# A transformer layer with routed experts: a third of the expert weights copied to bf16 in DRAM first, row gathers two tiles ahead, and the shared expert added by scatter

### What is the reference?

```python
x = L0_attn_x                                   # (4, 2048, 2048) float32
x = x + attn(layernorm(x), Wq, bq, Wk, bk, Wv, bv, Wo, bo)   # 16 heads of 128, causal
x = x + ffn(layernorm(x), ...)

def ffn(h):                                     # 16 experts, inner size 1024, top 4
    x = h.reshape(-1, 2048)
    scores = sigmoid(x @ gate_w.T)
    _, topk_idx = top_k(scores + expert_bias, 4)
    topk_w = take_along_axis(scores, topk_idx)
    topk_w = topk_w / sum(topk_w)
    combine = zeros(T, 16) with topk_w at topk_idx
    for each expert e:
        out += combine[:, e] * (silu(x @ w_gate[e].T) * (x @ w_up[e].T) @ w_down[e].T)
    return out + silu(x @ sw_gate.T) * (x @ sw_up.T) @ sw_down.T
```

### What was edited?

During attention, four of the twelve pieces of every expert (numbers 1, 4, 7 and 10) are copied from float32 to bf16, DRAM to DRAM, three copies behind each load of query weights and two behind each load of key weights. Their gathers then read the bf16 copy. The rows of tile t+1 are gathered ahead of the weights of tile t instead of behind them. The indices of the weights are computed earlier, and the first tile's weights are asked for as soon as they are there. The first residual sum is stored to the output itself; the shared expert's result goes to the `ybuf` buffers, evicted half by ScalarE and half by VectorE, and is added by an indirect scatter, as those of the experts are. Before, it was added to rows that were loaded again, and stored.

```diff
+EARLY = (1, 4, 7, 10)
+NB = len(EARLY)
...
+    d_wb = nc.dram_tensor("wt_bf", [NE * 128 * NB, 4096], BF16, kind="Internal").ap()
...
+                    def convert(n):
+
+                        nonlocal nconv
+                        for u in range(nconv, min(nconv + n, NE * NB)):
+                            pool.dma_start(out=wb_dst[u // NB, u % NB], in_=wt_src[u // NB, EARLY[u % NB]],
+                                           max_dma_last_dim=MDL).then_inc(s_conv, 16)
+                        nconv = min(nconv + n, NE * NB)
+
                     for h in range(2, NH):
                         pool.wait_ge(s_proj, head0[h - 2] + 2)
                         pool.dma_start(out=wqb[:], in_=d_wq[h], max_dma_last_dim=MDL).then_inc(s_wq, 16)
+                        convert(3)
                         pool.wait_ge(s_proj, head0[h - 2] + 6)
                         pool.dma_start(out=wkb[:], in_=d_wk[h], max_dma_last_dim=MDL).then_inc(s_wk, 16)
                         if h in (5, 9):
                             pool.wait_ge(s_proj, head0[h - 1])
                             pool.dma_start(out=wvb[:], in_=d_wv[h // 4 + 1], max_dma_last_dim=MDL).then_inc(s_wv, 16)
+                        else:
+                            convert(2)
...
                             sp.wait_ge(s_x1, 4 * (k + 1))
-                            sp.dma_start(out=d_x1[128 * k:128 * (k + 1), :],
+                            sp.dma_start(out=d_out[128 * k:128 * (k + 1), :],
                                          in_=x1[k % 2][:]).then_inc(s_x1st[k % 2], 16)
...
-                            sp.dma_start(out=xin[s % 2][:],
-                                         in_=d_x1[128 * s:128 * (s + 1), :]).then_inc(s_xin[s % 2], 16)
...
                         piece = NPC * ORDER[t - 1] + q
-                        pool.indirect_dma_start(
-                            ring[slot][:], None, d_wt[:],
-                            bass.IndirectOffsetOnAxis(ap=idx_w[:, piece:piece + 1], axis=0),
-                            bounds_check=last_w, oob_is_err=False).then_inc(s_ring[slot], 16)
+                        if q in EARLY:
+                            piece = NB * ORDER[t - 1] + EARLY.index(q)
+                            pool.indirect_dma_start(
+                                ring[slot][:], None, d_wb[:],
+                                bass.IndirectOffsetOnAxis(ap=idx_b[:, piece:piece + 1], axis=0),
+                                bounds_check=last_b, oob_is_err=False).then_inc(s_ring[slot], 16)
+                        else:
...
+                        rows = (idx_s[:, s:s + 1] if t == 0 else
+                                idx_x[:, CHUNK0[ORDER[t - 1]] + s:CHUNK0[ORDER[t - 1]] + s + 1])
...
+                    pool.wait_ge(s_conv, 16 * NE * NB)
+                    pool.wait_ge(s_idxw, 1)
+                    for q in range(9):
+                        weights(1, q)
                     pool.wait_ge(s_idx, 1)
-                    for q in range(8):
+                    gather(1)
+                    for s in range(NST - 1):
+                        scatter(0, s)
+                    for q in range(9, NPC):
                         weights(1, q)
-                    gather(1)
-                    for q in range(8, NPC):
-                        weights(1, q)
+                    scatter(0, NST - 1)
+                    gather(2)
                     for t in range(2, NTILE + 1):
-                        gather(t)
+                        if t < NTILE:
+                            gather(t + 1)
                         for q in range(9):
                             weights(t, q)
...
+                    invert(0)
+                    invert(1)
                     gate_up(0, 0, 3, shared_rhs, 2)
-                    pe.wait_ge(s_idx, 1)
+                    invert(2)
+                    invert(3)
+                    pe.wait_ge(s_invd, 1)
                     pe.wait_ge(s_mul, 16)
...
+                        for co in (1, 3):
+                            dve.wait_ge(s_down, d_no(t, s, co) + 1)
+                            if t == 0:
+                                dve.tensor_copy(ybuf[g % 4][:, co * 512:(co + 1) * 512], psD[1][:]).then_inc(s_ye[1], 1)
+                                continue
```

More of the change, by code:

```diff
@@ L57, in build_program @@
     d_out = nc.dram_tensor("out", [TL, C], F32, kind="ExternalOutput").ap()
-    d_x1 = nc.dram_tensor("x1_rows", [TL, C], F32, kind="Internal").ap()
+    d_wb = nc.dram_tensor("wt_bf", [NE * 128 * NB, 4096], BF16, kind="Internal").ap()
     d_x2 = nc.dram_tensor("x2_rows", [TL, C], BF16, kind="Internal").ap()
@@ L75, in build_program @@
         s_mask, s_bias = sem("mask"), sem("bias")
+        s_conv = sem("conv")
         with ExitStack() as ov:
@@ L192, in at_pool @@
                     pool.dma_start(out=wvb[:], in_=d_wv[1], max_dma_last_dim=MDL).then_inc(s_wv, 16)
+                    wt_src = d_wt.rearrange("(e p q) c -> e q p c", p=128, q=NPC)
+                    wb_dst = d_wb.rearrange("(e p q) c -> e q p c", p=128, q=NB)
+                    nconv = 0
+                    def convert(n):
[4 more added lines that the diff above has]
+                        nconv = min(nconv + n, NE * NB)
                     for h in range(2, NH):
@@ L574, in build_program @@
                     use_u = EO(nc.sbuf_tensor("use_u", [128, NTILE, NE], F32))
-                    tile_e = EO(nc.sbuf_tensor("tile_e", [128, 2, NTILE], F32))
+                    tile_e = EO(nc.sbuf_tensor("tile_e", [128, 3, NTILE], F32))
                     ge_hi = EO(nc.sbuf_tensor("ge_hi", [128, NST, NCHUNK + 1], F32))
@@ L613, in build_program @@
                 idx_x = EF(nc.sbuf_tensor("idx_x", [128, NCHUNK], I32))
+                idx_s = EF(nc.sbuf_tensor("idx_s", [128, NST], I32))
                 c_hi = EF(nc.sbuf_tensor("c_hi", [128, TOPK, NST], BF16))
@@ L618, in build_program @@
                 idx_w = EF(nc.sbuf_tensor("idx_w", [128, NTILE * NPC], I32))
+                idx_b = EF(nc.sbuf_tensor("idx_b", [128, NTILE * NB], I32))
+                row0b = EF(nc.sbuf_tensor("row0b", [128, NB], F32))
                 psG = [EF(nc.psum_tensor(f"psG{j}", [128, 512], F32)) for j in range(2)]
@@ L639, in build_program @@
                 s_ye = [sem("ye0"), sem("ye1")]
-                s_acc = [sem("acc0"), sem("acc1")]
+                s_idxw, s_invd = sem("idxw"), sem("invd")
                 s_xg = [sem(f"xgl{j}") for j in range(6)]
@@ L652, in build_program, with y_no @@
                     Y0.append(Y0[-1] + nsub(t))
+                def y_no(t, s):
+                    return s if t == 0 else NST + Y0[t] + s
                 def d_no(t, s, co):
-                    return 4 * s + co if t == 0 else 32 + 4 * (Y0[t] + s) + co
+                    return 4 * y_no(t, s) + co
                 def x_no(t, s, j):
@@ L683, in ffn_sp @@
                                          in_=lnb2[k % 3][:]).then_inc(s_x2d[k % 3], 16)
[L684 to L690, removed]
-                            sp.dma_start(out=xin[s % 2][:],
-                                         in_=d_x1[128 * s:128 * (s + 1), :]).then_inc(s_xin[s % 2], 16)
[L693 to L698, removed]
                 def ffn_pool(pool):
                     last_w = pool.to_reg(NE * 128 * NPC - 1)
+                    last_b = pool.to_reg(NE * 128 * NB - 1)
                     last_x = pool.to_reg(TL - 1)
@@ L717, in ffn_pool @@
                     pool.iota(row0[:], [[1, NPC]], base=0, channel_multiplier=NPC, **exact).then_inc(s_cpool, 1)
+                    pool.iota(idx_s[:], [[128, NST]], base=0, channel_multiplier=1).then_inc(s_cpool, 1)
+                    pool.iota(row0b[:], [[1, NB]], base=0, channel_multiplier=NB, **exact).then_inc(s_cpool, 1)
                     pool.wait_ge(s_womm, 4 * NST)
@@ L729, in weights @@
                         piece = NPC * ORDER[t - 1] + q
-                        pool.indirect_dma_start(
-                            ring[slot][:], None, d_wt[:],
-                            bass.IndirectOffsetOnAxis(ap=idx_w[:, piece:piece + 1], axis=0),
-                            bounds_check=last_w, oob_is_err=False).then_inc(s_ring[slot], 16)
+                        if q in EARLY:
[5 more added lines that the diff above has]
+                        else:
+                            pool.indirect_dma_start(
+                                ring[slot][:], None, d_wt[:],
+                                bass.IndirectOffsetOnAxis(ap=idx_w[:, piece:piece + 1], axis=0),
+                                bounds_check=last_w, oob_is_err=False).then_inc(s_ring[slot], 16)
                     def gather(t):
@@ L752, in scatter @@
                     def scatter(t, s):
-                        g = Y0[t] + s
+                        g = y_no(t, s)
                         d = d_no(t, s, 3)
                         if g == 0:
-                            pool.wait_ge(s_acc[0], 16 * 4)
-                            pool.wait_ge(s_acc[1], 16 * 4)
```

(111 more changed lines are left out.)

### Where does the old version spend its time?

How to read it: one execution, slowest core, us unless ns; L and a number is a source line. 1 busy time by engine, 2 the same in 40 slices (tenths; PEclk the granted TensorE clock), 3 DMA queues, 4 the chain that set the end, 5 groups by cost and what they waited for, 6 DMA issues and landing times.

```text
span 2966.5 us, 43103 instructions; the slowest of 8 cores (2950.4 to 2966.5 us)
## 1 busy us (share of the span) xinstructions
PE 2466.8 (83%) x16674; PEld 1410.3 (48%) x16674; DVE 836.7 (28%) x1662; ACT 708.8 (24%) x1127; POOL 508.0 (17%) x506
## 2 busy tenths in 40 slices
PE   3999999999775898869899879998688776876765
PEld 1445555555433344425466546565445444543543
DVE  4545555555444234521111111111111111111110
ACT  2334444444444111001112112111111111211110
POOL 0000000000000000102243223232224222421330
PEclk9999999999886898989999999999899988888887
DMA  6231211211006439499797997799789979797977
GB/s 175 96 60 27 46 27 21 52 22 22 15 15 110 153 134 189 64 247 192 128 171 133 178 166 120 128 175 174 126 141 160 177 127 169 126 176 130 157 127 134
DMA packets 84036, 355.38 MB, mean 120 GB/s; under 512 B 32384, under 2 KB 32640, under 8 KB 49024
## 3 DMA queue, kind: packets, MB, share of 16 engines
q0 software_dynamic: 75200, 298.07, 59.4%
q1 hardware_dynamic: 8640, 54.56, 5.2%
HBM read 812.95 MB, written 85.98 MB: 303 GB/s over the span
## 4 chain that ended last, share of the span: by engine, by line
PE 38%; DMA 19%; another core or an unknown queue 5%; issue 2%; POOL 1%; ACT 1%; DVE 1%; SPq 0%; POOLq 0%; DVEq 0%; ACTq 0%
PE psD L864 15%; DMA xg<-x_rows,idx_x 9%; PE psG L852 9%; PE psU L852 8%; DMA ring<-wt,idx_w 8%; PE psG L801 2%; PE psU L801 2%; PE psT L877 2%; DMA xin<-x_rows 1%; POOL ring L730 1%; ACT XTb L952 0%; DMA ring<-swt 0%; ACT XTa L952 0%; DMA bo_bf<-bo 0%
## 5 line engine op out<-in xcount | busy, mean ns | idle before, releaser
L730 POOL DMA_INDIRECT ring<-wt,idx_w x312 | 310.8, 996 | 735.6 <-PE psG L852 352.9
L877 PE MATMUL psT<-ident,xg 128*128 128x128 bf16 x992 | 87.1, 257 | 217.5 <-DMA xg<-x_rows,idx_x 193.3
L224 PE MATMUL psP<-ln1T,wkb 128*128 128x512 bf16 x1024 | 248.0, 388 | 0.0
L852 PE MATMUL psG<-XTb,ring 128*128 128x384 bf16 (+7 forms) x1664 | 219.9, 293 | 33.4 <-DMA ring<-wt,idx_w 33.4
L224 PE MATMUL psP<-wvb,ln1T 128*128 128x512 bf16 x1024 | 242.6, 384 | 0.0
L864 PE MATMUL psD<-ring,hb 128*128 128x512 bf16 x1024 | 230.7, 387 | 6.7 <-DMA ring<-wt,idx_w 5.8
L852 PE MATMUL psG<-XTa,ring 128*128 128x384 bf16 (+8 forms) x1664 | 204.2, 281 | 21.6 <-DMA ring<-wt,idx_w 20.0
L864 PE MATMUL psD<-ring,ha 128*128 128x512 bf16 x960 | 214.6, 385 | 0.0
L852 PE MATMUL psU<-XTb,ring 128*128 128x384 bf16 (+7 forms) x1664 | 209.1, 284 | 0.1
L852 PE MATMUL psU<-XTa,ring 128*128 128x384 bf16 (+8 forms) x1664 | 198.8, 276 | 2.1 <-issue 2.0
L852 PEld LDWEIGHTS psG<-XTb,ring 128*128 128x128 bf16 x1664 | 146.7, 101 | 102.9 <-issue 37.1
(11 more groups left out here) (214 smaller groups left out, 2752.7 us busy)
## 6 DMA issues: line engine op xcount, KB each, us to landing
xsl<-xkv SPq DMA_DIRECT2D x16, 1024.0 KB, 5.2
ring<-swt POOLq DMA_DIRECT2D x12, 1024.0 KB, 32.3
wvb<-wv POOLq DMA_DIRECT2D x4, 2048.0 KB, 17.6
wkb<-wk POOLq DMA_DIRECT2D x16, 512.0 KB, 5.3
wqb<-wq POOLq DMA_DIRECT2D x16, 512.0 KB, 5.4
wo_b<-wo POOLq DMA_DIRECT2D x4, 2048.0 KB, 36.5
xin<-xkv SPq DMA_DIRECT2D x8, 1024.0 KB, 6.4
x_rows<-x SPq DMA_DIRECT2D x8, 1024.0 KB, 4.2
```

Of the source, the lines that this page charges most:

```text
L224: mm = pe.matmul(psP[g % 2][:], lhs, rhs, start=(ct == 0), stop=(ct == NCT - 1))
L730: pool.indirect_dma_start(ring[slot][:], None, d_wt[:], bass.IndirectOffsetOnAxis(ap=idx_w[:, piece:piece + 1], axis=0), bounds_check=last ...
L852: mm = pe.matmul(ps[g % 2][:, 0:width], w[:, ct, (i // nrhs) * 128:(i // nrhs + 1) * 128], rhs_of(ct, i % nrhs), start=(ct == 0), stop=(ct ...
L877: tp = pe.transpose(psT[j][:, q * 128:(q + 1) * 128], XG[g % 6][:, (8 * j + q) * 128:(8 * j + q + 1) * 128], ident[:])
```

### How fast was the old version?

| | |
|---|---|
| median of 3 runs | 2955.17 us |
| profiled execution, its own time | 2968.77 us |
| its span on the slowest core | 2966.5 us |
| TensorE matmul busy | 2466.8 us (83%) |
| VectorE / ScalarE / GpSimd busy | 28% / 24% / 17% |
| software DMA queue | 298.07 MB, 59.4% of 16 engines' span |
| attention up to about | 1000 us |
| first matmul of the shared expert | 1124 us |
| first matmul of the routed experts | 1345 us |

### Did it help?

The edit saved 6.7% of the run time.

The changed kernel takes 2757.85 us, the median of four runs (2753.89 to 2764.53), against 2957.05 us of the kernel before. The ratio is 0.9332, with a 95% interval of 0.9305 to 0.9358: about 197 us, or 6.7%, are gone.

A forecast was written before the change was run, and what follows sets the result against it. Routed experts were taken as bounded by DMA (87 to 89% busy) and TensorE, lying close together. 193 + 26 + about half of 53 (245 us), plus 55 for clock, less 60 for overlap and 5 for heads, gave 2710 us, range 2610 to 2810.

The forecast's parts named there:

- Pieces: Routed experts: a bf16 piece costs about 3.1 us instead of 6.1, saving about 190 us of DMA work.
- Gathers: Routed experts: gathering rows two tiles ahead takes most of TensorE's 193 us wait for gathered rows.
- The copies: Attention: 64 copies of 6 us add 390 us of DMA time; later query and key weights cost 0 to 15 us.
- The strongest rival of the forecast: Attention: 14 heads wait 20 us each for copies, losing 280 us; cast copies gather no cheaper; near 3035 us (slower: 0.03).
- The shared expert: Shared expert: it no longer waits for reloaded rows, which saves 26 us.
- The clock: Routed experts: TensorE, idle less, regains granted clock, worth 50 to 60 of about 1230 us busy at 0.92.
- The fifth held back for imperfect overlap: Routed experts: DMA and TensorE nearly level with only thirteen buffers between lose a fifth of 245 + 55, 60 us.

### Why was the prediction right, and where its sum was not?

The prediction was 2710 us, 2610 to 2810, and a kernel faster by over 2% with a chance of 0.93. The time, 2757.85 us, is in the range and on the forecast side. The sum behind it did not hold in most of its terms, and that it came within 48 us is in part luck, as its errors had opposite signs.

**The main cause: a third of the weight pieces takes half the DMA time.** In the routed stage the DMA engines were 88% busy before and after, while the work fell from 1427 to 1235 us and the stage from 1621 to 1404 us. Kernels with and without each of the two parts of the change give the stage:

| routed stage, us | all pieces from float32 | four of twelve from bf16 |
|---|---|---|
| rows gathered behind the weights of the tile before | 1621 | 1477 |
| rows gathered ahead of them | 1537 (1529 with nothing else changed) | 1404 |

The cheap pieces are worth 133 to 144 us, the earlier gathers 73 to 92 us. These are times of one core each; over all eight cores they are 1614 to 1631, 1460 to 1478, 1537 to 1543 (1513 to 1529) and 1388 to 1410 us, so no two of the four cells overlap. With the copies taken away and the rest kept, the kernel took 0.965 of the time before, against 0.933 with them; with the cheap pieces but almost no copying (one expert's pieces gathered by all) it took 0.918. So the cheap pieces bring 0.047, or about 138 us, and the copies cost 0.015, about 44 us, give or take some 13 us by the intervals of the two ratios.

**Pieces: priced rightly, then mostly left out of the sum.** The prediction had a bf16 piece at half the DMA time and 190 us saved in all; the windows give 192. But it counted that saving only as half of the 53 us that TensorE visibly waited for weights, since most of the idle time was a wait for rows. That is the step that failed: the largest part of the gain was given 27 us and brought 133 to 144.

**Gathers: 193 us of waits for rows were counted as gained.** They vanished, but moving the gathers alone made the stage only 92 us shorter and the kernel 77 us faster. Rows and weights come through the same queue, so the wait for rows was mostly a wait for the DMA work ahead of them: with the gathers alone moved that work stayed near 1410 us, and TensorE waited 105 us for weights instead of 59. The earlier gathers let the same work be done with the engines 92% busy instead of 88%. With cheap pieces and the old order the wait for rows was 55 us. The two errors had opposite signs, and by this luck the total stayed near: 27 + 193 = 220 us of idle time were predicted to go, and 192 us went, 296 to 104.

**The copies: 6 us each and 0 to 15 us in all were predicted; they took 9.8 us each and 37 us in all.** Instead of 390 us of DMA time they need about 630, and the engines went from 15% to full between 200 and 900 us. Weights of keys landed after 30.5 us instead of 5.3, and TensorE waited for them seven times, 27 us together. The same 6240 matmuls ahead of the shared expert also took 14 us longer, 970.5 us for 956.9, at a mean granted clock of 0.94 for 0.95; these 14 us and the 27, less 3 us by which other waits shrank, make up the 37. With half as many copies (two of twelve pieces; one execution), the engines 71% busy, these matmuls took 955.6 us, no wait for key weights was left, and attention lost nothing. So it is the full queue that delays the heads, not traffic at 71% load. The strongest rival of the forecast, 20 us lost in every head or 280 us, had the mechanism right and its size over seven times too large; its other half, that cast copies are no cheaper to gather, was wrong. The step that failed here priced a DRAM to DRAM copy with a cast as if it were a load with a cast. In the Trainium skill, "HBM Reference", Specifications (TRN2), each core of a pair has about 358 GB/s of memory bandwidth. By that figure an estimate is 5.9 us for a piece that reads 2.10 MB and 8.8 us for a copy that also writes 1.05 MB; the traces have 6.1 us and 9.1 to 9.8 us, so they lie near a price by all bytes that DRAM reads or writes, the copy at full load 11% above it, though no run here separates that from the engines' own cost.

**The shared expert: 26 us predicted, 34 us measured.** From its first matmul to the first of the routed experts it took 221 us before and 187 us after, with or without the copies. The wait for evictions that waited for reloaded rows is gone, 26 us, and so are 7 us of waits for the codes that are inverted into indices, which the prediction did not count; a new wait of 5 us came, and TensorE was busy for 6 us less with the same work.

**The clock: 50 to 60 us predicted, 25 us measured.** The granted clock of the routed stage rose from 0.92 to 0.97, and TensorE was busy for 1300 us instead of 1325 for the same 9586 matmuls. The low clock had not lengthened the matmuls in proportion. Of the 25 us 18 were in the transposes of gathered rows, right behind the waits for them (84.0 us before, 66.3 after), while between 2000 and 2300 us the widest gate and up matmuls, of 384 columns, had a mean of 326 ns before, where the granted clock was 0.93, and after, where it was 0.98.

**The fifth held back for imperfect overlap.** 60 us were taken off for it. What really came off was 37 us in attention, 25 to 35 us of clock that was never there, and 28 us of idle time that did not go. By the prediction's terms the two profiles give 192 + 25 us in the routed stage and 34 in the shared expert, less 37 in attention: 214 us, against 197 between the medians, as the execution profiled before was 14 us above its median and the one after 4 below. Of TensorE's idle time 104 us are left in the stage, 27 of them waits for weights.

### What carries over to other kernels?

When every transfer of a stage goes through one queue whose engines are near 90% busy, price a change by the DMA work it takes off the stage, not by the wait that the chain happens to name: here 192 us of work gave 133 to 144 us, while removing a named wait of 193 us gave 73 to 92. Work moved to a stage where the DMA engines are idle is free only as long as it doesn't fill them: half of these copies cost nothing, all of them cost 37 us because loads of weights stood behind them. Price a copy within DRAM on its own, not from a load of the same size.

### What did the hardware show that was not expected?

- A DRAM to DRAM copy that reads 2.10 MB of float32 and writes 1.05 MB of bf16 took 9.1 us of the 16 DMA engines at 71% load and 9.8 us at full load, against 6.1 us for the same piece cast into SBUF.
- 60 GB/s of such copies beside attention changed TensorE's busy time over 400 us by 0.3 us and its granted clock not at all (1.00).
- A granted clock 0.05 lower over a stage of 1621 us went with only 25 us of matmul time, 18 of them in transposes right behind waits of 193 us in all.
